# Cross-attention with a quantised feed-forward on one core: Wo's low part in place over two batches, the last denominators and the first norm in other places

## The edit

`wo_raw` gets a place of its own at the start of the feed-forward's memory, and `wo_lo` lies over it, so the low part is written in place. The split of Wo goes chunk by chunk: ScalarE's four copies stand two and two later in slot B-2, VectorE's first chunk in slot B-2 and its second later in slot B-1. ScalarE's high attention parts of tiles 0 and 1 stand later. TensorE's last denominators and VectorE's last reciprocals with their product move from inside the first tile to ahead of it, and the norm of the first tile stands ahead of the last exponential.

```diff
+        with ExitStack() as early:
+            wo_raw = early.enter_context(nc.sbuf_tensor("wo_raw", [P, HPG, D], F32))
+        wo_lo = ffn("wo_lo", [P, HPG, D], F32R)
+        xm_sb = ffn("xm_sb", [P, D], F32)
         x1_sb = ffn("x1_sb", [P, 4, D], F32)
-        wo_raw = x1_sb
-        xm_sb = ffn("xm_sb", [P, D], F32)
-        wo_lo = ffn("wo_lo", [P, HPG, D], F32R)
         wo_hi = ffn("wo_hi", [P, HPG, D], F32R)
...
# TensorE
             def tile(i):
                 gate(i, 0)
                 gate(i, 1)
-                if i == 0:
-                    denominators(B - 1)
                 up(i, 0)
...
             for t in range(NT):
                 weigh_values(B - 1, t)
+            denominators(B - 1)
             transpose_quantised(0)
...
# ScalarE, slot(b)
                 save_keys(b + 1)
-                if b == B - 2:
-                    split_wo()
                 exponentials(b - 1, 1, 0)
                 save_out(b - 2)
-                if b == B - 1:
-                    split_attn(0)
-                    split_attn(1)
                 exponentials(b - 1, 1, 1)
                 save_values_t(b + 1)
                 put_shift(b, 0)
                 save_ctx(b + 2, 0)
+                if b == B - 2:
+                    split_wo(0)
+                    split_wo(1)
                 exponentials(b - 1, 1, 2)
                 save_ctx(b + 2, 1)
                 save_ctx(b + 2, 2)
+                if b == B - 2:
+                    split_wo(2)
+                    split_wo(3)
+                if b == B - 1:
+                    split_attn(0)
                 exponentials(b, 0, 0)
...
-            def split_wo():
+            def split_wo(c):
                 act.wait_ge(s["f_wo_in"], 16 * GROUPS)
                 act.wait_ge(s["ctxt_ready"], DB * B)
-                for c in range(HPG):
-                    nc.scalar.copy(wo_hi[:, c, :], wo_raw[:, c, :]).then_inc(s["f_woh"], 1)
+                nc.scalar.copy(wo_hi[:, c, :], wo_raw[:, c, :]).then_inc(s["f_woh"], 1)
...
             exponentials(B - 1, 0, 2)
+            split_attn(1)
             exponentials(B - 1, 1, 0)
             save_out(B - 2)
             exponentials(B - 1, 1, 1)
+            normal_tile(0)
             exponentials(B - 1, 1, 2)
-            normal_tile(0)
             save_out(B - 1)
...
# VectorE, slot(b)
                 maxima(b, 0, 3)
                 if b == B - 1:
                     scale_steps()
-                    split_wo(0)
-                    split_wo(1)
                 invert(b - 2, 0)
                 maxima(b, 1, 0)
                 invert(b - 2, 1)
                 maxima(b, 1, 1)
                 split_ctx(b + 2, 0)
+                if b == B - 1:
+                    split_wo(1)
                 maxima(b, 1, 2)
                 split_ctx(b + 2, 1)
                 split_ctx(b + 2, 2)
+                if b == B - 2:
+                    split_wo(0)
                 if b == B - 1:
                     split_wo(2)
                     split_wo(3)
...
             def split_wo(c):
                 dve.wait_ge(s["f_woh"], c + 1)
-                dve.wait_ge(s["v_ready"], B)
...
             def tile(i):
                 gate_hidden(i, 0)
                 gate_hidden(i, 1)
-                if i == 0:
-                    for n in range(HPG):
-                        invert(B - 1, n)
-                    normalise_out(B - 1)
...
             normalise_out(B - 2)
             add_residual(1)
+            for n in range(HPG):
+                invert(B - 1, n)
+            normalise_out(B - 1)
             for i in range(NTT + 1):
                 tile(i)
```

## The computation

```python
# x (32, 100, 512), ctx (32, 361, 512); 16 query heads in 4 groups, 32 wide; F = 2048
def xattn(query, key, value, mask, Wq, Wk, Wv, Wo):
    Q, K, V = query @ Wq / sqrt(32), key @ Wk, value @ Wv
    scores = einsum('bqghd,bkgd->bghqk', Q, K) + slopes * (k_index - q_index)
    w = softmax(where(mask, scores, min_float))
    return einsum('bghqk,bkgd->bqghd', w, V).reshape(b, q_len, 512) @ Wo

def bit_linear(x, w):            # x to 8 bits by its row maximum, w to -1, 0, 1
    return activation_quant(x) @ weight_quant(w).T

def ffn(x, w_gate, w_up, w_down, ln_weight):
    h = silu(bit_linear(x, w_gate)) * bit_linear(x, w_up)
    return bit_linear(rms_norm(h, ln_weight), w_down)

x = x + xattn(layernorm(x), ctx, ctx, mask, Wq, Wk, Wv, Wo)
x = x + ffn(layernorm(x), w_gate, w_up, w_down, ln_weight)
```

## Where the time went without the edit

| what | before |
|---|---|
| median of three runs | 1061.71 us |
| profiled execution, its own time | 1061.9 us |
| profiled execution, span of the core | 1060.1 us |
| TensorE busy | 977.5 us (92%) |
| VectorE busy | 850.3 us (80%) |
| ScalarE busy | 736.3 us (69%) |
| GpSimd busy | 527.8 us (50%) |

### Its profile

How to read it: one execution, slowest core, us unless ns; L and a number is a source line. 1 busy time by engine, 2 the same in 40 slices (tenths; PEclk the granted TensorE clock), 3 DMA queues, 4 the chain that set the end, 5 groups by cost and what they waited for, 6 DMA issues and landing times.

```text
span 1060.1 us, 18013 instructions
## 1 busy us (share of the span) xinstructions
PE 977.5 (92%) x6001; PEld 673.9 (64%) x6038; DVE 850.3 (80%) x1398; ACT 736.3 (69%) x1288; POOL 527.8 (50%) x636
## 2 busy tenths in 40 slices
PE   2569999999999999999999999779999999999997
PEld 2459998767767776776776675335555555555553
DVE  4767874688887888888788887679998898989886
ACT  4586763667777777776777777447777777777775
POOL 0032330254455445445545544747777666777763
PEclk9769999999999999999999999889999999999999
DMA  8955677755555555765555544000111111011100
GB/s 303 330 178 160 220 234 232 204 166 173 175 174 158 179 167 169 203 184 163 167 176 172 171 136 127 34 27 21 41 41 41 41 41 39 22 41 41 40 31 30
DMA packets 73273, 139.14 MB, mean 131 GB/s; under 512 B 8478, under 2 KB 31774, under 8 KB 72958
## 3 DMA queue, kind: packets, MB, share of 16 engines
q1 hardware_dynamic: 73182, 137.99, 41.9%
HBM read 97.99 MB, written 42.43 MB: 132 GB/s over the span
## 4 chain that ended last, share of the span: by engine, by line
PE 84%; ACT 5%; issue 4%; DVE 3%; DMA 2%; SPq 1%; POOL 1%; DVEq 0%; ACTq 0%; POOLq 0%
PE banks L745 16%; PE banks L556 10%; PE banks L595 9%; PE banks L797 7%; PE banks L632 7%; PE banks L619 7%; PE banks L523 7%; PE banks L728 7%; PE banks L549 5%; PE banks L644 2%; PE banks L788 2%; PE banks L483 2%; PE banks L583 1%; ACT v_t L936 1%; PE banks L512 1%
## 5 line engine op out<-in xcount | busy, mean ns | idle before, releaser
L1423 DVE TENSOR_REDUCE neg_max<-banks 100x2 f32<-100x724 f32 x256 | 233.8, 913 | 99.5 <-PE banks L595 96.6
L1168 POOL TENSOR_TENSOR psum<-probs 128x800 f32<-128x800 f32 x64 | 122.7, 1917 | 242.4 <-PE banks L644 222.6
L957 ACT ACTIVATE probs<-banks 128x800 f32<-128x800 f32 (+1 forms) x192 | 161.4, 840 | 78.3 <-PE banks L619 77.6
L1217 POOL TENSOR_TENSOR hw_sb<-h_sb,lnw_sb 128x512 f32<-128x512 f32 x100 | 141.4, 1433 | 40.1 <-DVE h_sb L1561 40.1
L595 PE MATMUL banks<-k_st,q_st 105*100 105x362 f32 x512 | 140.7, 356 | 10.6 <-DVE neg_max L1423 7.9
L1175 POOL TENSOR_TENSOR psum<-psum,probs 128x800 f32<-128x800 f32 x64 | 121.6, 1900 | 13.0 <-ACT probs L957 4.5
L595 PEld LDWEIGHTS banks<-k_st,q_st 105*100 105x100 f32 x512 | 72.6, 167 | 61.8 <-DVE neg_max L1423 36.0
L619 PE MATMUL banks<-q_st,k_st 105*128 105x400 f32 (+1 forms) x384 | 102.6, 349 | 1.7 <-ACT probs L957 1.6
L745 PE MATMUL banks<-gate_t,xq_t 128*128 128x512 bf16 x387 | 95.4, 384 | 5.1 <-DVE rden L1432 2.6
L745 PE MATMUL banks<-up_t,xq_t 128*128 128x512 bf16 x389 | 97.5, 383 | 0.6
L1432 DVE RECIPROCAL rden<-banks 128x100 f32<-128x100 f32 x128 | 97.9, 769 | 0.0
(11 more groups left out here) (171 smaller groups left out, 2155.7 us busy)
## 6 DMA issues: line engine op xcount, KB each, us to landing
k_st<-k_scratch SPq DMA_DIRECT2D x64, 297.0 KB, 3.4
ctx_sb<-in_ctx_dram SPq DMA_DIRECT2D x64, 256.0 KB, 2.9
q_st<-q_scratch SPq DMA_DIRECT2D x64, 250.0 KB, 3.1
k_scratch<-k_hi SPq DMA_DIRECT2D x64, 181.0 KB, 2.8
ctx_sb<-in_ctx_dram SPq DMA_DIRECT2D x32, 210.0 KB, 3.6
q_scratch<-q_hi SPq DMA_DIRECT2D x8, 800.0 KB, 3.7
q_scratch<-q_lo SPq DMA_DIRECT2D x8, 800.0 KB, 6.3
q_st<-q_scratch SPq DMA_DIRECT2D x64, 100.0 KB, 2.2
```

The source lines that it names most:

```text
L957: nc.scalar.activation(probs[0:k, t, 2 * h * QCOL:2 * (h + 1) * QCOL].rearrange("p (g q) -> p g q", g=2), st_bank[0:k, :, 0:QCOL], ACT.Exp ...
L1168: nc.gpsimd.tensor_tensor(psum2[0:TILE_N[0], part], probs[0:TILE_N[0], 0, part], probs[0:TILE_N[0], 1, part], ALU.add).then_inc(s["psum_ha ...
L1217: nc.gpsimd.tensor_tensor(hw_sb[:, part], h_sb[:, i % 2, part], lnw_sb[:, part], ALU.mult).then_inc(s["f_hw"], 1)
L1423: nc.vector.tensor_reduce(neg_max[0:S, h, :, SHIFT_AT + r], sq_bank[0:S, :, 0:KP], AX_X, ALU.max, negate=True).then_inc(s["max_done"], 1)
```

## Forecast, written ahead of the run

TensorE was taken as nearly gapless except between the last two batches and the feed-forward's second tile, where it waits on other engines. Gains of 3.3, 0.5, nothing and 4.9 us sum to 8.7 us: 1053.0 us, range 1050.0 to 1056.5 us.

## Measured

Faster: a run takes 0.52% less time than it did.

The changed kernel took 1056.68 us, the median of four runs (1055.49 to 1058.16), against 1062.56 us for the kernel before (four runs, 1060.29 to 1063.82). The ratio is 0.9948, with a 95% interval of 0.9925 to 0.997: it is faster by about 5.9 us by the medians (3.2 to 8.0 us by the interval), where 8.7 us were forecast. The profiled execution, the slowest of the four, took 1058.16 us over a span of 1056.4 us.

What follows compares the result with a forecast made beforehand.

Steps and rivals of the forecast that it cites:

- the first tile: First feed-forward tile: the 2.58 us reciprocal wait and slow matmuls behind it both go, 2.6 and 1.5 us; 4.9 us with denominators.
- the slot of batch 30: One batch before the last: ScalarE's Wo copies move to partial slack, VectorE's new low part delays a maximum; gain 0.5 us.
- the denominators would go into time in which TensorE idles anyway: Ahead of the first tile: denominators, 0.81 us, leave the tile for a stretch where TensorE idles anyway.
- the last slot: Last batch: two chunks of Wo's low part leave VectorE, TensorE's gap falls from 4.14 to about 1.3 us; 3.3 us gained.
- the seam: Between attention and first tile: nothing counted; norm, 0.82 us, moves earlier, but the first transpose must await GpSimd's last additions and denominators.
- the first two: Terms for the last batch, 3.3 us gained, and for one batch earlier, 0.5 us gained.
- The added 0.4 us for the clock: Last batch: some 0.4 us more gained for the clock, beyond the gap shrinking to about 1.3 us.
- VectorE's new low part: One batch before the last: Wo's low part, newly there on VectorE, delays a maximum, within a counted gain of 0.5 us.
- its strongest case against itself: GpSimd's additions hold the transpose 4 us, VectorE's low part stalls two maxima 3 us, slow clock costs 4 us: 1064 us.

## Review

### Why the gain came, and why it was smaller than predicted

The main cause of the gain, 5.9 us by the medians, is the first tile of the feed-forward: 4.70 of the 5.35 us by which the two profiles differ from the slot of batch 30 to the second tile. There the last reciprocals held TensorE for 2.58 us, and the eight matmuls behind them ran slow. With the denominators and reciprocals done ahead of the tile, it takes 13.40 us instead of 18.10 us from its transposes to the next tile's. Moved alone, without the rest of the change, they made the kernel 3.8 us faster (ratio 0.9965, 0.9952 to 0.9978). They are not the whole cause: the rest of the change without them made it 3.5 us faster (0.9956 to 0.9981). The prediction gave the first tile 4.9 us; 4.70 us were measured. For the tile itself this step was right; that the denominators would go into time in which TensorE idles anyway did not hold, as the third point below tells.

The prediction missed: 8.7 us were forecast, and the measured 1056.68 us lies just above the range's upper end of 1056.5 us, by less than the runs of the changed kernel differ among themselves (1055.49 to 1058.16 us). By the profiles the terms sum to 5.35 us: the last slot is short by 1.4 us, the slot of batch 30 by 1.05 us, the seam by 0.7 us and the first tile by 0.2 us. The steps that failed are the first two, mis-sized terms, and a hold between attention and the first tile that was put at nothing.

- Last slot, predicted 3.3 us, measured 1.93 us. That Wo's low part makes TensorE stand still was right: the gap fell from 4.14 to 1.26 us, 2.9 us. The added 0.4 us for the clock did not come: the matmuls stayed slow for 6.9 us instead of 4.5 us, and about 1 us was lost. With the same code in this slot, and only the denominators and reciprocals put back into the first tile, they were slow for 3.6 us and the slot gained 3.05 us (16.67 instead of 19.72 us), so the size of this term varies from one execution to the next. With the scale steps taken out of the slot as well and the gap at 0.83 us, the matmuls behind it were slow for 3.6 us too: the shorter gap did not keep the clock. What sets the length stays open.
- Slot of batch 30, predicted a gain of 0.5 us, measured a loss of 0.55 us. The place that ScalarE's copies of Wo left gave 0.34 us back (10.27 against 9.93 us up to the scores behind a wait of 0.83 us that both kernels have). But two of the copies now stand ahead of another exponential, and TensorE waits 0.68 us for that one. VectorE's new low part, which the prediction held against this term, delayed no maximum: it took 0.68 us, and VectorE idled 1.08 us behind it. Three other kernels with the copies in the new places have 15.51 or 15.52 us for this slot, and one with them in the old place 14.95 us.
- Between attention and the first tile nothing was counted, and 0.71 us were lost. The norm's move and what went before it brought the quantised x 3.9 us earlier, to 688.18 us. The denominators, put ahead of its transposes, then waited until 689.91 us for GpSimd's last addition and held the transposes until 691.45 us. The prediction named this order of GpSimd's work, and a hold of 4 us in its strongest case against itself, but let it cancel the norm's move without a price; the hold came to 3.3 us. With the second high attention part alone moved earlier, so that GpSimd makes the low part before its last additions, the kernel took 1053.41 us, 8.6 us under the kernel before (ratio 0.9926, 0.9911 to 0.9941).

So the hold by GpSimd is the largest loss inside the change: with the denominators' wait cut from 3.66 to 1.82 us, some 3 us more were gained (3.3 us by the medians, 2.7 us by the gains over the kernel before), 2.6 us of them by the traces in the stretch itself. It would also fit that the two halves of the change, 3.8 us for the first tile alone and 3.5 us for all the rest alone, bring 5.9 us and not 7.3 us together. The times alone do not show this, as the difference of 1.4 us lies within their intervals and the runs of one half spread over 5.8 us.

### What to carry to other kernels

When work moves ahead of a barrier in one engine's order, look up what it waits for itself: it turns that wait into one for all that stands behind it, here GpSimd's additions in front of the first transposes. A small producer that was put later on one engine (ScalarE's high part, 0.62 us) can push a whole queue of another engine back: here the denominators' wait for GpSimd was 3.66 us, and 1.82 us with that part put earlier. Price a closed gap by its idle time alone, and give the clock behind it no credit that rows at both levels don't show.

### What the runs showed of the hardware

By these rows VectorE can be held up by GpSimd inside an instruction. In the changed kernel the product of output and reciprocals ran beside a GpSimd addition, first by the timeline of VectorE, then by that of GpSimd:

```profile
688.10 2.23 DVE L1443 TENSOR_TENSOR attn_t<-o_sb,rden 128x400 f32<-128x400 f32 x1
...
694.50 0.57 DVE L1443 TENSOR_TENSOR attn_t<-o_sb,rden 128x400 f32<-128x400 f32 x1
```

```profile
687.86 2.04 POOL L1179 TENSOR_TENSOR psum<-psum,probs 128x800 f32<-128x800 f32 x1
```

The same instruction took 0.57 us with GpSimd idle and 2.23 us here, where it ended 0.43 us after the addition did. The scale steps, three elements a row, took 0.70 us in the last slot beside such an addition. It can go the other way: at 654.08 us a chunk of Wo's low part kept its 0.68 us on VectorE, and the addition beside it took 2.66 us, where such additions take 1.89 us. The Trainium skill (SBUF — State Buffer, section SBUF: two separate sides) says that VectorE, in instructions with two inputs in SBUF among others, and GpSimd share a pair of ports under an exclusive lock, held for a whole instruction, and that the other one blocks; these rows agree, with the product ending behind the addition.

TensorE ran at one of two rates: in the changed kernel the granted clock was 0.51 of full speed from 666.1 to 672.9 us, so nearly all at 1.2 GHz, and 1.00, which is 2.4 GHz, from 673 to 685 us. It had waited 1.26 us just before it slowed, and was busy for all of the slow 6.8 us. Eight matmuls of the weighted values took 1.56 or 0.88 us, sixteen down products at the very end from 3.63 to 5.31 us. With the same code in the last slot, the slow stretch lasted 6.9 us in the changed kernel and 3.6 us in the one with the denominators and reciprocals put back into the first tile. The Trainium skill (TensorE: Matmul & The Clock Gate, Part 1) says that the count of slow matmuls after a kernel's start varies from run to run of the same kernel; these two lengths, in the middle of a kernel, vary in the same way.
